# The last GpSimd sum of a tile's row operands, moved into the next step

## What was changed

`coefs` is split into its two products and its sum. In a step, the products for the second operand row (r = 1) of tile s+5 stay at the end; their sum, with the signal `k_operands`, is issued in the next step, right behind `deviation1(s + 2)`. Products, sums and their number stay as they were.

```diff
             def coefs(t, buf, r):
 
+                coef_products(t, r)
+                coef_sum(t, buf, r)
+
+            def coef_products(t, r):
+
                 q = rows_of(t)
...
                 n = 12 * (t - 1) + 6 + 3 * r
-                a0, b0, a1, b1_, op = ((co[0], top[0], co[1], top[1], ADD), (co[1], top[0], co[0], top[1], SUB))[r]
                 wait_apart(pool, low_prod, n)
-                nc.gpsimd.tensor_tensor(prod[0], a0, b0, MULT).then_inc(low_prod, 1)
-                nc.gpsimd.tensor_tensor(prod[1], a1, b1_, MULT).then_inc(low_prod, 1)
+                nc.gpsimd.tensor_tensor(prod[0], co[r], top[0], MULT).then_inc(low_prod, 1)
+                nc.gpsimd.tensor_tensor(prod[1], co[1 - r], top[1], MULT).then_inc(low_prod, 1)
+
+            def coef_sum(t, buf, r):
+
+                n = 12 * (t - 1) + 6 + 3 * r
                 wait_apart(pool, low_prod, n + 2)
                 nc.gpsimd.tensor_tensor(high[:, buf, r, :, :].rearrange("p q (c a) -> p q c a", c=BATCH),
-                                        prod[0], prod[1], op).then_inc(low_prod, 1)
+                                        prod[0], prod[1], (ADD, SUB)[r]).then_inc(low_prod, 1)
                 if r:
                     wait_apart(pool, low_prod, n + 3)
                     nc.gpsimd.sem_inc(k_operands, 1)
...
                 if has(s, 2):
                     deviation1(s + 2)
+                if rows and (not is_static(s) or 0 < s <= ROW_TILES - POOL_LEAD):
+                    coef_sum(s + POOL_LEAD - 1, half, 1)
...
                 if more:
-                    coefs(s + POOL_LEAD, 1 - half, 1)
+                    coef_products(s + POOL_LEAD, 1)
```

## What the kernel has to compute

```python
h = tok(x, log_dt, B_ri, inv_A_real, A_imag)    # [8, 256, 512]: 2 * Re(sum_n Ct * exp(dA_log * l))
h = concatenate([h, txt], axis=1)               # [8, 333, 512]
# attention: a decaying running sum over the rows
q, k, v = split(layernorm(h) @ w_qkv, 3)        # q, k through elu + 1
kv, ks = decay_scan(k * v), decay_scan(k)
h = h + (q * kv / clip(sum(q * ks), 1e-6)) @ w_out
# feed-forward, both products with 8-bit activations and ternary weights
y = layernorm(gelu(bitlinear(layernorm(h), w1, b1)), gamma, beta)
h = h + bitlinear(y, w2, b2)
```

## Where the time went without the edit

| | before |
|---|---|
| median of 3 runs | 696.67 us (695.77 to 697.27) |
| the profiled execution's own time | 695.99 us |
| span in the profile | 694.2 us |
| granted TensorE clock, mean | 0.95 |
| TensorE busy | 585.0 us (84%) |
| VectorE busy | 531.0 us (76%) |
| ScalarE busy | 418.8 us (60%) |
| GpSimd busy | 350.3 us (50%) |

### Profiler output for the unedited kernel

One profiled execution on the slowest core, in us unless ns is written; L12 is line 12 of the kernel. 1 busy time (PEld: TensorE's weight loads), 2 busy tenths in 40 slices (PEclk: granted clock), 3 DMA queues, 4 the chain that ended last, 5 costly groups with the idle time before them and its releaser, 6 DMA issues. The chain is left out here.

```text
span 694.2 us, 12929 instructions
## 1 busy us (share of the span) xinstructions
PE 585.0 (84%) x4800; PEld 441.6 (64%) x4800; DVE 531.0 (76%) x791; ACT 418.8 (60%) x545; POOL 350.3 (50%) x381
## 2 busy tenths in 40 slices
PE   2137785699999999999999999999999999999444
PEld 2127574576786786776867867776867867766211
DVE  5989669579778777786787687878888788787652
ACT  1476563356757567557666575676686576576542
POOL 1067968866967868669669677122122222211110
PEclk9977799699999999999999999999999999999776
DMA  6960124001111011011111110110000100100000
GB/s 220 406 245 39 32 97 132 15 17 31 32 32 32 16 36 26 28 30 30 30 30 25 35 29 19 32 35 29 19 28 16 30 17 15 30 16 1 16 15 12
DMA packets 29555, 34.28 MB, mean 49 GB/s; under 512 B 18021, under 2 KB 19429, under 8 KB 28621
## 3 DMA queue, kind: packets, MB, share of 16 engines
q1 hardware_dynamic: 28940, 30.37, 14.5%
q10 hardware_dynamic: 576, 3.41, 1.5%
HBM read 24.07 MB, written 10.96 MB: 50 GB/s over the span
## 5 line engine op out<-in xcount | busy, mean ns | idle before, releaser
L1170 PEld LDWEIGHTS bank_qk<-xT,wqkv_sb 128*128 128x128 f32 x1344 | 157.3, 194 | 10.3 <-issue 10.2
L1170 PE MATMUL bank_qk<-xT,wqkv_sb 128*128 128x128 f32 x1344 | 160.8, 278 | 0.8 <-ACT xT L566 0.8
L622 ACT ACTIVATE arena<-arena,small 128x1024 f32<-128x1024 f32 x42 | 49.9, 1234 | 97.0 <-DVE small L982 97.0
L398 POOL TENSOR_TENSOR kprod<-tab 128x512 f32 (+1 forms) x60 | 68.6, 1156 | 40.7 <-DVE w1T L861 34.2
L1184 PE MATMUL bank<-w2T,arena 128*128 128x512 bf16 x336 | 84.5, 393 | 5.4 <-ACT arena L608 5.4
L440 POOL TENSOR_TENSOR small<-small 128x1 f32<-128x1 f32 x63 | 34.9, 554 | 101.3 <-DVE small L966 98.0
L953 DVE SCALAR_TENSOR_TENSOR arena<-bank_pair,small,arena 128x1024 f32<-128x1024 f32 x42 | 53.8, 1281 | 41.5 <-PE bank_pair L1198 41.5
L1170 PE MATMUL bank<-xT,wqkv_sb 128*128 128x128 f32 x672 | 84.4, 280 | 0.0
L1225 PE MATMUL bank<-wout_sb,arena 128*128 128x512 f32 x168 | 80.2, 623 | 4.4 <-DVE arena L923 4.4
L1198 PE MATMUL bank_pair<-w1T,arena 128*128 128x512 bf16 x336 | 81.3, 386 | 2.6 <-DVE arena L953 1.8
L1170 PEld LDWEIGHTS bank<-xT,wqkv_sb 128*128 128x128 f32 x672 | 79.1, 193 | 0.5 <-issue 0.5
(11 more groups left out here) (161 smaller groups left out, 1069.9 us busy)
## 6 DMA issues: line engine op xcount, KB each, us to landing
h_sb<-token_rows SPq DMA_DIRECT2D x21, 256.0 KB
out_dram<-arena SPq DMA_DIRECT2D x20, 256.0 KB
arena<-in_L_ffn_w_dram SPq DMA_DIRECT2D x1, 4096.0 KB, 17.6
arena<-in_L_ffn_w_dram SPq DMA_DIRECT2D x2, 2048.0 KB, 15.0
token_rows<-kst SPq DMA_DIRECT2D x16, 256.0 KB, 2.6
wqkv_sb<-in_L_attn_w_qkv_dram SPq DMA_DIRECT2D x1, 3072.0 KB, 24.7
token_rows<-in_txt_dram SPq DMA_DIRECT2D x1, 1232.0 KB
w1T<-in_x_dram SPq DMA_DIRECT2D x1, 1024.0 KB, 5.5
```

The source lines that it names most:

```text
L398: nc.gpsimd.tensor_tensor(prod[i], factors[i][0], factors[i][1], MULT).then_inc(low_prod, 1)
L622: nc.scalar.activation(part, part, ACT.Identity, bias=half_up, scale=sc3).then_inc(z3_ready, 1)
L1170: ins = nc.tensor.matmul(bank[:, f * P:(f + 1) * P], wqkv_sb[:, k, w0 + f * P:w0 + (f + 1) * P], xT[:, k, :], start=(k == 0), stop=(k == D ...
```

## Expected

TensorE was taken to bound the kernel, waiting about 1.1 us a step; the numerator's slack allowed 0.5 us a step over about ten steps, 5 us, giving 691.7 us, between 686.5 and 697.5.

## Timing with the edit

The kernel now needs 1.2% less time.

The changed kernel takes 688.38 us (median of 4 runs, 686.24 to 689.34), against 696.58 us for the kernel before (4 runs). The ratio is 0.9878, with a 95% interval from 0.9853 to 0.9904: 8.2 us faster.

A forecast was written before the change was run, and what follows sets the result against it.

The forecast's parts named there:

- What bounds the kernel: Steady steps: TensorE runs almost without a gap; its one repeated wait, for the normalized tile, is about 1.1 us a step.
- When the deviation would end: GpSimd's deviation ahead of the first norm: starts at about 209.6, not 211.04; shift at about 212.0 in place of 213.55.
- The cap: GpSimd's numerator before VectorE's division: still ends near 220.20, about 0.5 us free, so only 0.5 us a step is gained.
- lighter contention: Case for GpSimd and VectorE: if their contention gets lighter, all 1.1 us a step come, 11 us at most.
- The sum: Total gain forecast: 0.5 us a step over about ten steps (eight, and one at each end), 5 us.
- The way to a slower end: Moved sum collides with VectorE's query product; numerator 0.3 us beyond its slack, ten steps lose 3 us, 699.7 us; slower: 0.15.

## Looking back

### Why the prediction was right, and which terms were too small

**The cause.** The kernel got faster (688.38 against 696.58 us) because TensorE no longer waits about 1.1 us a step for the tile that the first norm makes. GpSimd's deviation, three small operations which that norm needs, stood behind a sum of 1.27 us that nobody needed so soon. With the sum moved into the next step but still ahead of the deviation the kernel took 696.43 us, as before. With the new order kept and ScalarE held up ahead of the norm by two added operations (1.93 and 0.54 us), it took 696.67 us: the lateness alone gives all of the gain back.

**What bounds the kernel** was said to be TensorE, nearly without a gap, with one repeated wait of 1.1 us a step. Right: in 150 to 400 us that wait summed to 8.6 us before and is absent after.

**When the deviation would end** was forecast as 212.0 in place of 213.55 in the step that was read, 2.6 us behind the mean in place of 4.15 us: the first two operations slip in before VectorE's scan, the third is held until the scan ends. Right in kind: after, the first two began before the scan, and the third took 1.03 us beside it and ended 0.07 us behind it. It came even sooner than forecast, 2.10 us behind the mean, because the scan was no longer stretched by the sum ahead of it (1.29 us, where it had shown 1.87). The Trainium skill, page "SBUF — State Buffer", section "Summary: rules for kernel authors", says that when a VectorE instruction with two SBUF inputs and a GpSimd instruction that reads SBUF meet, the second one to issue "fully blocks" until the first has finished. The trace agrees in kind: before, the scan started beside a GpSimd sum that ended at 210.86 and was done at 212.01, 1.15 us later, and VectorE's query product, beside the moved sum, shows 1.14 us after, where it had 0.69. That product ended 0.55 us behind the sum, sooner than its 0.69 us alone, so the rows show most of such a wait and not all of it.

**The cap.** The prediction held that not all of the 1.1 us would reach the end of a step, since GpSimd's numerator of the attention had only about 0.5 us to spare before VectorE's division, which needs it. Right: after, the division follows the numerator by 0.08 to 0.10 us in each of steps 2 to 10, where it had 0.44 to 0.55 us. With the numerator moved ahead of one product as well the kernel took 684.36 us; the same move in the kernel before left 696.06 us, no change. The forecast named lighter contention as the case in which all of the 1.1 us would come, 11 us in all. It did get lighter, the scan going from 1554 to 1384 ns on average, and yet the numerator held steps 3 to 10 to 0.6 us each.

**The sum was too small**: 5 us forecast, 8.2 us measured. It was 0.5 us a step over about ten steps, and it was too small in two places. The gain of a step that the numerator caps was put at 0.5 us. Steps 3 to 10 gained 0.63 us each, 5.0 us together, because the numerator's end didn't stay where it was: counted from VectorE's affine operation of the step before, it came 0.17 us sooner on average over steps 2 to 10. In the step that was read it came 0.29 us sooner (22.76 us, where it had been 23.05), and there the deviation's first operation had fallen from 0.96 to 0.19 us. And the cap was applied to every step, though the steps at the two ends escape it. TensorE's transpose of the tile in step 2 comes ahead of the first division that the numerator holds up, and that step gained 1.09 us. In step 11 GpSimd has no products ahead of the numerator, which ends 1.8 us before the division, and that step gained 0.80 us, as much as TensorE had waited in it. That GpSimd makes operands in steps 0 to 10 only could be read from the code. Step 1 gave another 0.42 us; as TensorE's granted clock differed there too (0.94 from 142 to 147 us, where it had been 0.82), how much of that is the change's stays open. These make 7.3 of the 7.9 us between the profiled executions.

**The way to a slower end** that was named, the moved sum colliding with VectorE's query product and making the numerator late, is there in its first half: the product took 0.45 us longer, and GpSimd's next products waited 0.50 us. It was paid for by what no longer collides ahead of it, the scan and the deviation's first operation, so the numerator came no later on average.

### What to carry to other kernels

On an engine that runs its instructions in order, look for long operations without a deadline that stand just ahead of short ones on somebody else's path, and let the short ones pass; the engine needn't be busy for this to pay. Size the gain by the wait at the bounding engine and by the slack of whatever ends next, and take that slack step by step: steps without the extra work have another cap. Once the first wait is gone, the next one that the slack named is worth its own move: the numerator's was worth nothing before and 4 us behind the change.

### What the runs showed of the hardware

In the profiled execution of the kernel with the sum ahead of the deviation, three steps were 1 to 2 us longer than their like in the kernel before. In each of them TensorE's granted clock was lower: 0.65 from 142 to 147 us, at the start of step 1 (0.82 in the kernel before), 0.67 from 410 to 415 us in step 10 (1.00 before), and 0.76 in step 3. Busy time of the engines and the granted clock in three stretches of step 3 (the clock is the figure behind PEld, DVE, ACT and POOL):

```profile
208.00:215.00 7.00, 6.30 (x74) 3.53 (x70) 6.59 (x13) 4.82 (x8) 6.43 (x8) 1.00 0.00 0
215.00:222.00 7.00, 6.60 (x33) 4.36 (x34) 3.54 (x5) 4.49 (x8) 6.72 (x6) 0.76 0.20 41
222.00:229.00 7.00, 7.00 (x42) 5.09 (x41) 6.30 (x7) 4.73 (x6) 0.61 (x2) 1.00 0.16 37
```

A mean of 0.76 lies between the two levels, 1.2 and 2.4 GHz, so part of the stretch ran at the lower one; before it TensorE had been busy for 6.30 of 7 us and had waited 1.10 us for the tile, about as long as in that kernel's other steps with a moved sum. The step took 29.22 us, where its like takes 27.5. Such steps may be part of why the runs of one kernel lie up to 4 us apart (694.24 to 698.5 us here). With one trace of each kernel that isn't shown.
